# K's readiness told for each half of the heads, and maxima products over 64 rows in place of 128

### What does this kernel compute?

```python
x = x + xattn0(layernorm(x), ctx)      # 16 heads, softmax(Q K^T / 4) V, then Wo
x = x + ffn0(layernorm(x))             # gate/up/down through a table of 16 weights
x = x + xattn1(layernorm(x), ctx, mask)  # int8-like rounding of the inputs and of Wq, Wo
x = x + ffn1(layernorm(x))             # 12 experts, top 3
# in each attention:
scores = einsum('bhsd,bhtd->bhst', Q, K) * scale (+ mask)
attn = softmax(scores, axis=-1)
ctx = einsum('bhst,bhtd->bhsd', attn, V)
```

### What was edited?

The semaphore of K is split in two, one for each `s`, of 9 transfers. The scores wait for both; the maxima wait for the one of `s = 0` at unit 0 and for the one of `s = 1` at unit 3; ScalarE, which writes the next K over the staging tile, waits for the one of its half. The maxima product contracts over its own head's 64 partitions alone.

```diff
-    khat_ready = sems("khat_ready")
+    khat_ready = [sems(f"khat_ready_{h}") for h in ("low", "high")]
...
-                                 k_parts[:, s, part, c * 512:c * 512 + 512]).then_inc(khat_ready[l], 16)
+                                 k_parts[:, s, part, c * 512:c * 512 + 512]).then_inc(khat_ready[s][l], 16)
...
-                te.wait_ge(khat_ready[l], 16 * 18 * (b + 1))
+                for s in range(2):
+                    te.wait_ge(khat_ready[s][l], 16 * 9 * (b + 1))
...
             if u == 0:
                 te.wait_ge(qhat_ready[l], 16 * 8 * (b + 1))
-                te.wait_ge(khat_ready[l], 16 * 18 * (b + 1))
                 if masked:
                     te.wait_ge(mask_ready, 16 * (b + 1))
+            if u in (0, 3):
+                te.wait_ge(khat_ready[s][l], 16 * 9 * (b + 1))
...
-            te.matmul(o, qhat[l][:, j, s, :], khat[l][:, j, c * MC:c * MC + n],
+            te.matmul(o, qhat[l][64 * s:64 * s + 64, j, s, :], khat[l][64 * s:64 * s + 64, j, c * MC:c * MC + n],
                       start=not masked, stop=True).then_inc(m_mm[l], 1)
...
-                    pl, v = count_before(l, b, 16 * 18, 16 * 18 - 1)
-                    wait(ac, khat_ready[pl], v)
+                    pl, v = count_before(l, b, 16 * 9, 16 * 9 - 1)
+                    wait(ac, khat_ready[s][pl], v)
```

### Where does the old version spend its time?

The page is one execution under the profiler, slowest core; times in us unless marked ns, Lnnn a source line. Parts: engine busy times, 40 slices in busy tenths (PEclk is TensorE's granted clock), DMA queues, the critical chain, the costliest instruction groups (busy, mean ns, idle before and its releaser), DMA issues.

```text
span 5262.2 us, 120608 instructions
## 1 busy us (share of the span) xinstructions
PE 4257.9 (81%) x46825; PEld 3110.9 (59%) x46825; DVE 3661.9 (70%) x6726; ACT 2505.6 (48%) x5142; POOL 3159.0 (60%) x3414
## 2 busy tenths in 40 slices
PE   3358888888889888888889898998888887509992
PEld 1136666666666666666666666666666664406662
DVE  5957777777777777777777777777777775621113
ACT  1235555555555555555555555555555553413330
POOL 1416666666666666666666666666666664662225
PEclk8569999999999999999999999999999998559995
DMA  3254444444444444444443344334444432332223
GB/s 86 68 144 79 85 85 85 84 86 86 82 85 84 85 84 83 83 83 83 83 84 83 83 83 83 83 83 83 83 83 83 83 70 38 92 140 85 66 65 104
DMA packets 398713, 444.62 MB, mean 84 GB/s; under 512 B 103116, under 2 KB 374276, under 8 KB 394052
## 3 DMA queue, kind: packets, MB, share of 16 engines
q1 hardware_dynamic: 387428, 398.71, 35.4%
q10 hardware_dynamic: 3520, 18.48, 1.3%
q0 software_dynamic: 7200, 19.67, 1.1%
HBM read 178.96 MB, written 95.68 MB: 52 GB/s over the span
## 4 chain that ended last, share of the span: by engine, by line
PE 53%; DVE 25%; POOL 10%; issue 5%; ACT 3%; DMA 3%; SPq 1%; POOLq 0%; DVEq 0%; ACTq 0%
PE bank L746 9%; DVE mx L1392 9%; PE bank L724 8%; POOL rest L1241 7%; PE bank L679 7%; PE bank L698 5%; PE bank L719 5%; PE bank L951 3%; PE bank L814 3%; PE bank L700 3%; PE bank L763 3%; PE bank L966 2%; DVE k_parts L1420 2%; DVE shift L1458 2%; POOL xd_dram L1307 2%
## 5 line engine op out<-in xcount | busy, mean ns | idle before, releaser
L1241 POOL TENSOR_TENSOR rest<-probs 128x400 bf16<-128x400 f32 x3072 | 2768.8, 920 | 1489.3 <-ACT probs L1012 1481.1
L1392 DVE TENSOR_REDUCE mx<-bank 100x1 f32<-100x482 f32 (+1 forms) x3072 | 1906.0, 651 | 560.1 <-PE bank L746 549.0
L1012 ACT ACTIVATE probs<-bank 128x400 f32<-128x400 f32 x3072 | 1510.3, 503 | 1564.0 <-PE bank L679 1523.3
L746 PE MATMUL bank<-khat,qhat 128*100 128x482 bf16 (+1 forms) x3072 | 1191.5, 413 | 452.2 <-DVE mx L1392 356.7
L698 PE MATMUL bank<-v_mem,probs 128*128 128x33 bf16 (+1 forms) x12288 | 1202.1, 183 | 65.3 <-POOL rest L1241 59.2
L700 PE MATMUL bank<-v_mem,rest 128*128 128x33 bf16 (+1 forms) x12288 | 1174.8, 179 | 0.0
L679 PE MATMUL bank<-qhat,khat 128*128 128x200 bf16 x6144 | 1109.1, 265 | 38.3 <-DMA qhat<-m_parts 19.6
L698 PEld LDWEIGHTS bank<-v_mem,probs 128*128 128x128 bf16 (+1 forms) x12288 | 967.1, 99 | 240.0 <-POOL rest L1241 120.4
L700 PEld LDWEIGHTS bank<-v_mem,rest 128*128 128x128 bf16 (+1 forms) x12288 | 871.0, 99 | 62.4 <-issue 0.5
L679 PEld LDWEIGHTS bank<-qhat,khat 128*128 128x128 bf16 x6144 | 574.4, 106 | 320.0 <-issue 70.0
L746 PEld LDWEIGHTS bank<-khat,qhat 128*100 128x100 bf16 x3072 | 358.3, 127 | 631.9 <-DVE mx L1392 518.4
(11 more groups left out here) (247 smaller groups left out, 4076.2 us busy)
## 6 DMA issues: line engine op xcount, KB each, us to landing
khat<-k_parts SPq DMA_DIRECT2D x1152, 128.0 KB, 6.3
c_dram<-c_parts SPq DMA_DIRECT2D x32, 1536.0 KB, 6.3
c_parts<-c_dram SPq DMA_DIRECT2D x96, 512.0 KB, 4.2
ctx_t<-in_ctxT SPq DMA_DIRECT2D x32, 1444.0 KB, 6.3
v_mem<-in_mask ACTq DMA_DIRECT2D x32, 564.1 KB
arena<-in_w SPq DMA_DIRECT2D x24, 640.0 KB, 5.6
xd_dram<-zero_row SPq DMA_DIRECT2D x32, 392.0 KB
acc<-xd_dram SPq DMA_DIRECT2D x49, 256.0 KB, 2.8
```

Of the source, the lines that this page charges most:

```text
L746: te.matmul(o, qhat[l][:, j, s, :], khat[l][:, j, c * MC:c * MC + n], start=not masked, stop=True).then_inc(m_mm[l], 1)
L1012: nc.scalar.activation(probs[:, g % 4, 0:4 * S], sc_bank[g % 2][:, 0:4 * S], ACT.Exp).then_inc(exp_done[l], 1)
L1241: po.tensor_tensor(rest[:, g % 4, 0:4 * S], probs[:, g % 4, 0:4 * S], hi, ALU.subtract).then_inc(res_done[l], 1)
L1392: ve.tensor_reduce(mx3[:, h, s * 4 + jj, c:c + 1], mx_bank[u % 2][0:S, 0:min(MC, T - c * MC)], AX.X, ALU.max).then_inc(m_red[l], 1)
```

### What were the times without the change?

| what | before |
|---|---|
| time, median of 3 runs | 5259.56 us (5255.93 to 5265.57) |
| profiled execution | 5263.94 us, span 5262.2 us |
| PE (TensorE) busy | 4257.9 us, 81% |
| DVE busy | 3661.9 us, 70% |
| POOL busy | 3159.0 us, 60% |
| ACT busy | 2505.6 us, 48% |
| chain that ended last | PE 53%, DVE 25%, POOL 10%, issue 5% |

### Faster or slower?

Change in run time: +4.5%.

| what | before | after |
|---|---|---|
| time, median of 4 runs | 5262.57 us | 5500.19 us (5490.8 to 5509.33) |
| ratio, 95% interval | | 1.0447 (1.0424 to 1.0469) |
| span of the profiled execution | 5262.2 us | 5491.7 us |
| PE busy | 4257.9 us | 4712.9 us |
| granted clock over the span | 0.896 | 0.852 |

A forecast was written before the change was run, and what follows sets the result against it. TensorE, nearly without a break in the attention phase, was taken to bound, DVE's reductions second. Changes cost 364 us, less 38 falling into waits, 94 of maximum waits and 66 of K: 166 us slower, 5420 us, range 5200 to 5540.

The forecast's parts named there:

- The main cause: At edges between 128-row and smaller products on TensorE: some 0.08 us for each change of row size, 64 rows behaving as 36.
- The sum of the pauses: TensorE over 32 items: 142 changes an item, 4,544 in all, 364 us, less 38 us for those falling into a wait.
- TensorE's waits for DVE to reduce a maximum: Attention phase, 470 waits, 257.5 us: TensorE reaches them later, so they lose about 0.2 us each, or 94 us.
- The step that failed: TensorE's clock: the prediction's sum has no term for it.
- K's wait: Attention phase, 66.0 us in 41 waits under "issue", read as K's last transfer: splitting the semaphore should remove nearly all.
- The product itself: Maxima product, 3,072 instructions at 413 ns: over 64 rows it streams the same 482 columns, so gets no shorter.

### Why was the prediction right on the whole, and where a step of it failed?

The prediction was 5420 us, in a range of 5200 to 5540 us, and slower with a chance of 0.72. The time is 5500.19 us: the direction and the range held, the loss of 238 us was put at about 160.

**The main cause was named rightly.** The main cause of the loss is a pause at each change of row size: TensorE pauses wherever it goes from products over more than 64 rows to one over 64 (the maxima product, Q by K to find a head's maximum), and again on the way back. I had read that from the values products (attention weights by V) of 36 rows that the kernel before has already, and had taken 64 rows to behave alike. In the changed kernel the way in went from 25 to 107 ns and the way out from 222 to 335 ns, and the number of such changes from 2,024 to 5,789. In a kernel that kept its maxima over 128 rows and had as many changes through small added products, the time was 165 us above that of its control, in which the added products ran over 128 rows (5462.28 against 5297.01 us). That is the larger part of the loss. With half of the maxima products over 96 rows the kernel took 5281.74 us, only 19 us above before, and the way in stayed at 25 ns. The Trainium skill, TensorEngine Tiling (Array Packing), section Tiling Modes, says that a change of tiling mode drains TensorE, and lists modes of 128, 64 and 32 rows. By that rule products over 64 rows, if they run in a mode of their own, should pause at their edges, and those over 96, which fit only the one of 128, should not. The traces agree: 107 ns against 25.

**The sum of the pauses came out by errors that cancel.** I took 4,544 added changes at 0.08 us, 364 us. The trace has 3,765, fewer because some 64-row products stand beside a 36-row product, and a way in and out costs 82 + 113 = 195 ns, 0.098 us a change: 367 us before anything is absorbed. TensorE's waits for DVE to reduce a maximum gave back 81 us where I had said 94.

**The step that failed is the clock, which the prediction left out.** It treated TensorE's clock as unchanged and put its cost at nothing. The kernel with the 64-row products alone, and K's semaphore as before, took 5533.58 us, 270 us more than before; 165 us of that are what the pauses cost in the pair of runs above, and 105 us remain. The trace shows where they can come from: the fall to 1.2 GHz that each second slot has anyway lasted longer (a slot is the stretch of 48 steps in which one item passes one layer's scores; a pair of slots covers both layers), 1,106 us in the attention phase against 461, and the first steps of the next slot ran at the lower level (4.46 us against 3.12 for the first, 3.53 against 1.90 for the second). With about the same number of pauses from small added products, and the long products over 128 rows, it was 444 us. So the longer stretches are bound to the long products over 64 rows and not to the pauses. With half of the products over 96 rows, without pauses, it was 543 us and the time 19 us (0.27%) above before; that points to the number of rows in work, but executions of one kernel differ by nearly as much in their time at 1.2 GHz as these 82 us, and what the clock follows is not settled.

How large the clock's part is stands less firmly than that it exists. Those first two steps are 2.33 us longer, in each of 32 pairs of slots, than in the kernel with the added small products over 64 rows: 75 us. A check of the 105 us: with half of the products over 64 rows the kernel took 125 us more than before and added 2,400 changes, for which the pauses take 165 x 2,400 / 3,870 = 102 us; the 23 us left go with 143 us more at 1.2 GHz, 0.16 us for each, and so do 105 us with 645. But among executions of one and the same kernel, a microsecond more at 1.2 GHz went with about 0.25 us more time (by the clocks and spans of 58 executions), which would make it 160 us. So 75 to 160 us is an estimate of its range.

**K's wait was credited to the wrong part of the change.** The prediction took 66 us off for telling the readiness of each half separately. The products over 64 rows removed that wait by themselves: with them and the single semaphore the wait for K's last transfer (under "issue", as the profile names no releaser) was 7.7 us. TensorE came to it a little later (0.1 to 0.3 us, counted from DVE's last write of K), and K's last transfer landed 1.4 us sooner, for a reason that no run here isolates. The split then still took off 33 us (5533.58 to 5500.19). Its direct part is small: 0.27 us a pair of slots in step 17, where the first maxima product of an item stands, or 9 us in all, and some 5 us in the waits of the first and the last item (24.7 to 19.5 us). The rest goes with less time at 1.2 GHz, 976 us against 1,106, though one execution of each is all that this rests on. Where TensorE wasn't slowed, with 64 rows only in the first three units of an item and layer, the split gave 5229.82 us, ratio 0.9935 (0.9918 to 0.9951).

**The terms side by side:** 165 us for the pauses, net of waits, 105 held to be the clock, less 33 for the split is 237 us; 238 were measured. That they meet proves nothing, as the 105 are a remainder of the same measurements. The firm terms are the pauses and the split, each from a pair of runs; the clock's is borne out in direction and rough size by the lengths of the steps.

**The product itself got no cheaper**, as predicted. It streams the same 482 columns and at full clock is recorded at 398 ns instead of 389 in the mean. Its weight load of 100 columns took 122 ns over 128 rows and 118 over 64, in the median; the load of 128 columns for a values product took 97 (ns: least, median, longest; first and third line before, second after):

```profile
L746 PEld LDWEIGHTS bank<-khat,qhat x2932: 121/122/207, 402.4 to 4378.8; 128*100 128x100 bf16 x196
L748 PEld LDWEIGHTS bank<-khat,qhat x2931: 117/118/158, 402.3 to 4598.8; 64*100 64x100 bf16 x196
L698 PEld LDWEIGHTS bank<-v_mem,probs x2927: 92/97/152, 1999.9 to 2999.9; 128*128 128x128 bf16 x196
```

The Trainium skill, TensorE: Matmul & The Clock Gate, section LDWEIGHTS (loading the stationary operand), says that the load's time goes by the columns and not by the rows. For the rows the trace agrees, 122 ns against 118; for the columns it does not, as 128 of them loaded faster than 100.

### What carries over to other kernels?

In this kernel, shortening the contraction of a TensorE product to 64 rows saved no time in itself and cost a pause of about 0.2 us for each excursion from a stream of full products. So keep zeros in the unused half and contract over 128 (96 rows did not pause here). To run such products one behind the other should make the pauses fewer, but was not tried. If a finer readiness needs the half-height product, use it only for the units that come before the other half has landed; here, with 64 rows in the first three units alone, that turned 4.5% slower into 0.65% faster. When a change makes the engine on the critical path slower, don't add up the waits elsewhere in the kernel as if they would still be there, and look at the granted clock of the stretches where it already falls.

### What did the runs show of the hardware that I had not expected?

The clock stayed low though TensorE was busier: at the turn from one slot to the next it was 9.81 of 10 us busy at a granted clock of 0.50 with maxima over 64 rows, where the kernel before stood at 0.93 with 9.34 us busy. Busy time in the profile alone didn't tell at which level the engine ran.

A maxima product over 64 rows in the upper half started together with a values product over 36 rows in the lower half, inside the group of the latter. In the program it stands behind both of the 36-row products, but by the trace it starts ahead of the second. The PE timeline after:

```profile
2159.62 0.19 PE L699 MATMUL bank<-v_mem,probs 36*128 36x33 bf16 x1
2159.62 0.40 PE L748 MATMUL bank<-khat,qhat 64*100 64x480 bf16 x1
2159.66 0.17 PE L701 MATMUL bank<-v_mem,rest 36*128 36x33 bf16 x1
```

The distance there is 4 ns in the median of the 210 places at full clock. By the tables of steps all of them are maxima of heads with `s = 1`, whose rows are 64 to 127; where a product with `s = 0` meets the 36 rows, in step 14 of one slot, the short distance never shows. It happens at 10 of the 96 steps of a pair and is too rare to pay for the pauses.
